# Leaving a sum of two attention outputs to the accumulation of the next matmul, instead of adding them on VectorE first

**Trace summary.** One profiled execution on the slowest core, in us unless ns is written; L12 is line 12 of the kernel. 1 busy time (PEld: TensorE's weight loads), 2 busy tenths in 40 slices (PEclk: granted clock), 3 DMA queues, 4 the chain that ended last, 5 costly groups with the idle time before them and its releaser, 6 DMA issues.

```text
span 3508.2 us, 75846 instructions
## 1 busy us (share of the span) xinstructions
PE 2871.1 (82%) x31896; PEld 2297.6 (65%) x31896; DVE 2264.1 (65%) x5990; ACT 1847.5 (53%) x4106; POOL 474.3 (14%) x535
## 2 busy tenths in 40 slices
PE   5788887788888668888885879997888899786895
PEld 3566665466666457777774667876767688575474
DVE  4766656665666489888887755457575634764527
ACT  3566665456666468777774444344544433454232
POOL 1110101210000132222221101120010211002000
PEclk8899998889999789988997899997999999797897
DMA  2000000000000100000001000010010000101000
GB/s 93 1 2 1 1 2 1 1 1 1 2 1 1 52 7 7 7 7 7 7 1 43 20 3 25 1 49 2 3 49 3 25 1 14 37 3 49 1 1 25
DMA packets 16997, 48.95 MB, mean 14 GB/s; under 512 B 1168, under 2 KB 9616, under 8 KB 14096
## 3 DMA queue, kind: packets, MB, share of 16 engines
q1 hardware_dynamic: 16656, 44.10, 3.6%
HBM read 41.99 MB, written 2.10 MB: 13 GB/s over the span
## 4 chain that ended last, share of the span: by engine, by line
PE 53%; DVE 32%; ACT 10%; issue 3%; POOL 1%; DMA 0%; DVEq 0%; SPq 0%; POOLq 0%; ACTq 0%
PE ps L324 7%; DVE LN L2009 5%; PE ps L315 5%; PE ps L1887 3%; PE ps L1349 3%; PE ps L381 3%; PE ps L468 3%; DVE M L484 2%; PE ps L289 2%; DVE LN L2022 2%; PE ps L1360 2%; DVE RS L239 2%; ACT LN L263 2%; PE ps L1831 2%; ACT LN L297 1%
## 5 line engine op out<-in xcount | busy, mean ns | idle before, releaser
L297 ACT COPY LN<-ps 128x512 f32<-128x512 f32 (+4 forms) x560 | 287.2, 550 | 295.8 <-PE ps L289 63.0
L276 POOL TENSOR_TENSOR RS<-RS,MISC 128x4 f32<-128x4 f32 x184 | 188.8, 1026 | 1499.1 <-DVE RS L258 793.3
L484 DVE TENSOR_REDUCE M<-ps 128x6 f32<-128x768 f32 x256 | 241.5, 955 | 132.6 <-PE ps L468 93.8
L289 PE MATMUL ps<-cons,LN 128*128 128x128 f32 x672 | 127.4, 329 | 185.3 <-ACT LN L263 91.5
L289 PEld LDWEIGHTS ps<-cons,LN 128*128 128x128 f32 x672 | 90.9, 166 | 228.8 <-ACT LN L263 82.0
L2009 DVE TENSOR_TENSOR LN<-LN 128x1024 f32<-128x1024 f32 (+2 forms) x192 | 219.9, 1145 | 27.9 <-ACT LN L297 16.2
L381 PE MATMUL ps<-LN 32*128 32x256 f32 x1024 | 188.2, 441 | 54.5 <-DVE LN L520 31.6
L315 PE MATMUL ps<-LN,wAB 128*128 128x512 f32 x384 | 202.5, 660 | 15.5 <-DVE LN L952 15.5
L1887 PE MATMUL ps<-LN,wAB 128*128 128x128 f32 x1024 | 153.0, 313 | 73.8 <-ACT LN L297 73.3
L628 DVE TENSOR_REDUCE M<-ps 128x12 f32<-128x1536 f32 x64 | 112.4, 1757 | 150.4 <-PE ps L371 150.4
L384 PE MATMUL ps<-LN 32*128 32x256 f32 x1024 | 202.4, 474 | 4.3 <-DVE M L484 4.3
(11 more groups left out here) (361 smaller groups left out, 7395.0 us busy)
## 6 DMA issues: line engine op xcount, KB each, us to landing
LN<-frame SPq DMA_DIRECT2D x16, 1024.0 KB, 4.9
wAB<-wb SPq DMA_DIRECT2D x16, 256.0 KB, 2.7
LN<-frame SPq DMA_DIRECT2D x8, 512.0 KB, 3.5
LN<-wd SPq DMA_DIRECT2D x8, 512.0 KB, 6.4
wAB<-wa SPq DMA_DIRECT2D x1, 3840.0 KB, 16.4
wCs<-wc SPq DMA_DIRECT2D x1, 2336.0 KB, 10.6
XA<-xin SPq DMA_DIRECT2D x8, 256.0 KB, 7.9
y<-XA SPq DMA_DIRECT2D x8, 256.0 KB, 2.3
```

The source lines that it names most:

```text
L276: pool.e.tensor_tensor(c.r[:, 40:44], c.r[:, 36:40], mhalf, ALU.pow).then_inc(*c.G.inc((k, "rstd")))
L289: ins = pe.e.transpose(ps[:, n * 128:(n + 1) * 128], src[:, n, :], ident)
L297: act.e.copy(dst, ps).then_inc(*c.A.inc(named(k, done)))
L484: return dve.e.tensor_reduce(cols[:, 2 - 2 * h:4 - 2 * h, :, q.at], src, X_AX, ALU.max, negate=True)
```

**Starting point.**

- median of 3 runs: 3510.71 us (3510.2 to 3511.37)
- profiled execution: 3510.2 us
- its span: 3508.2 us
- TensorE matmuls busy: 2871.1 us (82%)
- VectorE busy: 2264.1 us (65%)
- ScalarE busy: 1847.5 us (53%)
- GpSimd busy: 474.3 us (14%)
- the chain that ended last, by engine: TensorE 53%, VectorE 32%, ScalarE 10%, issue 3%

**Computes.**

```python
def self_attention(x, Wq, Wk, Wv, Wo, bo):
    b, t, _ = x.shape
    mh = lambda z: z.reshape(b, t, HEADS, DH).transpose(0, 2, 1, 3)
    q, k, v = (mh(x @ Wq), mh(x @ Wk), mh(x @ Wv))
    lo = local_attn(q[:, :NLOCAL], k[:, :NLOCAL], v[:, :NLOCAL])
    go = causal_linear_attn(q[:, NLOCAL:], k[:, NLOCAL:], v[:, NLOCAL:])
    out = jnp.concatenate([lo, go], axis=1)
    out = out.transpose(0, 2, 1, 3).reshape(b, t, DIM)
    return out @ Wo + bo
...
for i in range(DEPTH):
    x = x + self_attention(layer_norm(x, ln1_g[i], ln1_b[i]), Wq[i], Wk[i], Wv[i], Wo[i], bo[i])
    h = layer_norm(x, ln2_g[i], ln2_b[i])
    x = x + (jax.nn.gelu(h @ W1[i] + b1[i], approximate=False) @ W2[i] + b2[i])
```

**Modification.** The VectorE addition of `lin` into `XT` is taken out. ScalarE copies `lin` from PSUM into a buffer of its own, `LT`, right behind its copy of `onT`; `LT` lies where `O4` lies, which `l1` does not use. The output projection runs two matmuls for each of the four tiles, one over `XT` and one over `LT`, summed in PSUM, where it ran one. The first 64 columns of each batch of `LT` are set to zero by GpSimd once for each group.

```diff
@@ views01
+                    "LT": M[:, 512:1024].rearrange("p (b c) -> p b c", b=2),
@@ pe_l1
+            LT = v["LT"].rearrange("p b c -> p (b c)")
...
             pe_tr4(pe, c, k, ON1, 1, c.A, "onT")
-            ps = c.bank(pe, 0, c.D, (k, "lin"))
+            ps = c.bank(pe, 0, c.A, (k, "lin"))
             pe.wait_ge(c.D, (k, "cn"))
...
             ps = c.bank(pe, 0, c.D, (k, "z"))
-            pe.wait_ge(c.D, (k, "lin"))
+            pe.wait_ge(c.A, (k, "lin"))
+            pe.wait_ge(c.A, (k, "onT"))
             for t in range(4):
                 s = slice(t * 128, (t + 1) * 128)
-                ins = pe.e.matmul(ps[:, s], XT[:, s], wv(f"l1o{i}"), start=True, stop=True)
+                pe.e.matmul(ps[:, s], XT[:, s], wv(f"l1o{i}"), start=True, stop=False)
+                ins = pe.e.matmul(ps[:, s], LT[:, s], wv(f"l1o{i}"), start=False, stop=True)
             ins.then_inc(*c.P.inc((k, "z_pe")))
@@ dve_l1
             yield
-            dve.wait_ge(c.A, (k, "onT"))
-            dve.wait_ge(c.P, (k, "lin_pe"))
-            xt, lin = (x.rearrange("p (b c) -> p b c", b=2)[:, :, 64:256] for x in (XT, c.ps[0][:, :]))
-            dve.e.tensor_tensor(xt, xt, lin, ALU.add).then_inc(*c.D.inc((k, "lin")))
             yield
@@ act_l1
             act_copy(act, c, k, v["XT"], c.ps[1][:, :], "onT_tr", "onT")
+            act_copy(act, c, k, v["LT"][:, :, 64:256],
+                     c.ps[0][:, :].rearrange("p (b c) -> p b c", b=2)[:, :, 64:256], "lin_pe", "lin")
@@ pool_l0
+            pool.e.memset(v["LT"][:, :, 0:64], 0.0)
```

**After the run.** Slower: a run takes 0.52% more time than it did.

| | before | after |
|---|---|---|
| median of 5 runs | 3511.37 us (3510.2 to 3517.25) | 3532.57 us (3525.18 to 3534.24) |
| ratio | 1 | 1.0052, interval 1.0037 to 1.0066 |
| profiled execution | 3510.2 us, span 3508.2 us | 3526.35 us, span 3524.3 us |
| matmuls busy, whole span | 2871.1 us | 2884.4 us |
| VectorE busy, whole span | 2264.1 us | 2249.2 us |

The interval is 13 to 23 us of 3511; the ratio gives 18 us. The two medians of the table are 21 us apart.

The account below looks back on a forecast made before the run. TensorE was taken to bound the first phase, the only one changed; 27 us of matmuls - 10 gained + 3 for copies = 20 us over 3510.7, lowered to 16: 3527 us, range 3504 to 3541 us.

Parts of the forecast that it names:

- Removing the addition: First phase, 32 attention passes: taking out VectorE's 0.55 us addition was to gain 10 us.
- most of the 14 us of TensorE waits go: First phase: most of TensorE's waiting that the addition ended (11.7 + 1.5 + 1.0 us) vanishes, counted as 10 us gained.
- The copy on ScalarE: First phase: 32 copies, 15 us in all, move onto ScalarE; about a fifth, 3 us, should show.
- The strongest way to the other side: VectorE's freed 17.7 us of work and 35.5 us of blocked queue outweigh the matmuls: about 3500 us; chance of faster 0.10.
- The allowance: First phase: some added matmul time falls where TensorE would have waited anyway, so 16 us is taken instead of 20.
- The sum: Whole change, before the allowance: 27 - 10 + 3 = 20 us over 3510.7 us.
- the main term: Output projections of the first phase: eight matmuls where there were four, on the chain of waits, add about 27 us.

**Why the prediction was right, and where a step was off.**

**The second matmul sets the result.** The main cause of the measured 18 us (0.52%) is the second set of four 128-column matmuls in each of 32 output projections. Put alone into the kernel before, with the addition kept, it cost 26 us; without it the changed kernel was 8 us faster than before. The prediction had 27 us, from the projection's 2.5% share of the chain of waits, on which 27 of the 32 projections stood. After the change the projection held 5.1% of it. A matmul took 0.89 / 4 = 0.22 us before, and the second one took the same.

The Trainium skill states in "FP8 and Floating Point Precision", section "TensorE Precision Notes", that true FP32 takes four passes through the array, and in "TensorE: Matmul & The Clock Gate", section "Back-to-back issue gap", that an isolated matmul of 128 columns takes 134 cycles at 2.4 GHz, and one in a stream of weight loads and matmuls some 81 ns. Four passes make an estimate of 4 x 134 / 2.4 = 223 ns by the first figure and of 324 ns by the second. The trace agrees with the first, with 0.22 us for one of either set, each with its weight load. Here the sum in PSUM needed matmuls that would not have run otherwise.

**Removing the addition.** The prediction took 10 us for what it gives back. With the addition left out and nothing in its place the kernel was 16 us faster, 9 us at equal granted clock (TensorE's mean clock over the execution, 1 being full speed). The size fits at equal clock; the rest came with a higher clock, which the prediction did not have as a term.

**The waits that were to vanish did not.** The step "most of the 14 us of TensorE waits go" failed in the changed kernel. (The 14 us count 1.0 us of idle time twice, once for the weight load and once for its matmul.) Before, TensorE waited 11.7 us for the addition in front of its transposes, as VectorE still held the PSUM bank that two lanes share. After the change it waited 10.3 us for ScalarE's copies there. Behind both was one bank; its holder changed, and nearly all of the waiting stayed. With the addition left out and nothing in its place the wait was still 5.4 us, for ScalarE's earlier copy of the local output. In that kernel's profiled execution the wait fell by 6.3 us and the first phase was 6.0 us shorter; where the rest of the 9 to 16 us came from was not settled.

**The copy on ScalarE.** The prediction had 3 us. The kernel with the copies and without the second matmul was 8 us slower than the one without either by the medians, 4 us (2 to 6.5) at equal clock, and 0.3 us in the two profiled executions, which had the same clock. The 3 us lie inside this; the size is not known better.

**VectorE's freed time.** The strongest way to the other side was that VectorE, freed of 17.7 us of work and 35.5 us of blocked queue, gives back more than the matmuls cost. It did not, since over half of the freed time was spent at the next wait: in front of the maxima VectorE waited 177.8 us for TensorE's scores, where it had waited 148.1 us. VectorE was ready sooner for work that TensorE had not done yet.

**The allowance.** The sum was 20 us, and 4 us were taken off because some of the matmul time would fall where TensorE waited anyway. This step was off: of 28.5 us of added matmuls 26 to 28 showed, and at equal clock the whole change cost 23 us, more than the sum. The lower 18 us went with a higher granted clock, a mean of 0.901 over 31 executions of the changed kernel against 0.897 over 17 of the kernel before, for which the prediction had no term. So the main term was right, and that the total came so near is in part luck: a deduction for one reason stood in for another.

**What the clock explains and what it does not.** After the result, 28.5 us of added matmuls stood against a first phase (the only one that the change touches) that was 12.8 us longer in the profiled execution, at a granted clock of 0.92 where it had been 0.90. One reading was that TensorE's added work pays for itself by a higher clock. With the second matmul alone it did not: the mean clock stayed at 0.897, the phase was 26.3 us longer and the kernel 26 us slower. The pair of profiles had compared executions at different clocks. The changed kernel does run at the higher clock, and why it does is open.

**What to carry to other kernels.**

Before an addition is moved into the accumulation of a matmul, price the matmul that has to be run for it on the engine that bounds the stage: here 0.89 us of TensorE time on the chain replaced a 0.55 us addition on an engine with room. The useful half of the change was the one that took the addition off VectorE (with the copy in its place 8 us faster than before), and it was the extra matmul that lost. When a wait is for a bank and not for a value, moving the reader to another engine can move the wait with it, as here from 11.7 to 10.3 us.

**What the runs showed of the hardware.**

The time of one and the same kernel went with TensorE's mean granted clock at about 2.2 us for 0.001; the kernel before took 3510.41 us at 0.899 and 3525.91 us at 0.893. That is nearly as much as the whole change, so one profile before and one after can't be subtracted to a few us. The records of 128 matmuls of 256 columns had a mean of 434 ns in the profile of before and of 413 ns in that of the change, with nothing changed in them, at clocks of 0.90 and 0.92. The clock alone does not set this mean: it was 440 ns at a clock of 0.91 in the kernel with the addition out and the copy in. The kernels ran at mean clocks of 0.897 (before, and with the second matmul alone) to 0.901 (the change); why the ones without VectorE's addition tend to the higher value was not settled.
